# Value products from fp16 halves, with the softmax's division moved behind them

### What does this kernel compute?

```python
h = jnp.maximum(_layernorm(x, axis=-1), 0.0)
qkv = (h @ w_qkv).reshape(b, n, 3, H, hd).transpose(2, 0, 3, 1, 4)
q, k, v = (qkv[0], qkv[1], qkv[2])
attn = jnp.einsum('bhnd,bhmd->bhnm', q, k) * scale
attn = jnp.where(attn_mask[None, None] == 0, -jnp.inf, attn)      # attn_mask = adj
attn = jax.nn.softmax(attn, axis=-1)
o = jnp.einsum('bhnm,bhmd->bhnd', attn, v).transpose(0, 2, 1, 3).reshape(b, n, d)
o = o @ w_proj + b_proj
ln = (o - mu) * jax.lax.rsqrt(var + LN_EPS) * ln_gamma + ln_beta   # mu, var of o
x = x + o + ln
```

### What was edited?

v and the transposed probabilities are kept as two fp16 halves instead of fp32, and a value product is three fp16 products. ScalarE writes the high halves, VectorE subtracts them from PSUM for the low ones; this goes for each transposed half tile and for each unit of v. The probabilities are no longer multiplied by the reciprocal sums before they are transposed. Instead VectorE writes the reciprocals, repeated over 64 columns for each head, as fp32 (128 x 128 for each tile), TensorE transposes two such tiles for each chunk into the bank of `ps_o`, ScalarE copies them to `inv_b`, and VectorE multiplies `ps_o` by them into `o_f`. ScalarE and GpSimd split `o_f` into the halves that the output projection reads. VectorE now does a slot's filler result and statistics ahead of its two masks; the low halves of head 0 come between the masks, those of head 1 after them. In the slots with hidden rows, those are transposed after head 1's probabilities and the filler.

```diff
-        v = sb("v", [P, 2, TILES, 2 * P], F32)
+        v = sb("v", [P, 2, 2, TILES, 2 * P], F16)
-        pt = sb("pt", [P, 2, 2, TILES, 2 * P], F32)
+        pt = sb("pt", [P, 2, 2, 2, TILES, 2 * P], F16)
...
@@ TensorE: transposes, values, batch
-                pe.wait_ge(probs_ready, m + 1)
+                pe.wait_ge(exp_ready, m + 1)
...
-                    since(pe, ot_ready, n)
+                    since(pe, o_scaled, n)
+                    pe.wait_ge(inverted, 2 * n + 2)
+                    for i in range(2):
+                        turned = nc.tensor.transpose(ps_i[:, i * P:(i + 1) * P], inv_sum[:, n % 2, i, :], ident[:])
+                    turned.then_inc(inv_turned, 1)
...
-                    for h in range(2):
-                        col = (w % 2) * P + h * HD
-                        last = nc.tensor.matmul(ps_o[h * HD:(h + 1) * HD, :], v[:, w // 2, t, col:col + HD],
-                                                pt[:, c % 2, h, t, :], start=(t == 0), stop=(t == TILES - 1))
+                    for ve, pe_ in ((1, 0), (0, 1), (0, 0)):
+                        for h in range(2):
+                            col = (w % 2) * P + h * HD
+                            last = nc.tensor.matmul(ps_o[h * HD:(h + 1) * HD, :], v[:, w // 2, ve, t, col:col + HD],
+                                                    pt[:, c % 2, pe_, h, t, :], start=(t == 0 and ve == 1),
+                                                    stop=(t == TILES - 1 and ve == pe_))
...
+                    if behind:
+                        transposes(g - 1, 1)
+                    if here:
+                        do(here[0], 1, 2, b + here[1], None, ps_f[:])
                     if ht is not None:
                         for i in range(2):
-                            pe.wait_ge(pt_ready, 2 * (2 * (g - 1)) + i + 1)
+                            pe.wait_ge(pt_ready, 2 * (2 * (g - 1) + 1) + i + 1)
...
@@ VectorE
-            def normalise(g, h):
-                m = 2 * g + h + 1
-                dve.wait_ge(exp_ready, m)
-                nc.vector.reciprocal(inv_sum[:, h:h + 1], row_sum[:, h:h + 1]).then_inc(inverted, 1)
-                dve.wait_ge(inverted, m)
-                nc.vector.tensor_scalar(probs[:, h, :], probs[:, h, :], inv_sum[:, h:h + 1],
-                                        None, ALU.mult).then_inc(probs_ready, 1)
+            def invert_sums(g):
+                dve.wait_ge(exp_ready, 2 * g + 2)
+                since(dve, inv_turned, g // 2 - 1)
+                nc.vector.reciprocal(inv_sum[:, g // 2 % 2, g % 2, :].rearrange("p (h d) -> p h d", h=2),
+                                     row_sum[:, g % RING, :].unsqueeze(2).broadcast_to([P, 2, HD])).then_inc(inverted, 1)
+            def low_transposed(g, h, j, chunk):
+                c, col = j // 2 % 2, j % 2 * P
+                for half in range(2):
+                    tiles = slice(half * 4, half * 4 + 4)
+                    dve.wait_ge(pt_high, 2 * (2 * g + h) + half + 1)
+                    nc.vector.scalar_tensor_tensor(
+                        out=pt[:, c, 1, h, tiles, col:col + P], in0=ps_t[:, half, :, :], scalar=P_SCALE,
+                        in1=pt[:, c, 0, h, tiles, col:col + P], op0=ALU.mult, op1=ALU.subtract).then_inc(pt_ready, 1)
+            def scale_heads(n):
+                dve.wait_ge(heads_ready, n + 1)
+                dve.wait_ge(inv_ready, n + 1)
+                since(dve, ot_ready, n - 1)
+                nc.vector.scalar_tensor_tensor(out=o_f[:, n % 2, :], in0=ps_o, scalar=1.0 / P_SCALE,
+                                               in1=inv_b[:, n % 2, :], op0=ALU.mult,
+                                               op1=ALU.mult).then_inc(o_scaled, 1)
...
+                    if behind:
+                        invert_sums(g - 1)
+                    if s % 2 and g >= 5:
+                        scale_heads((g - 5) // 2)
                     if prior:
                         take(prior[0], b + prior[1], ps_f[:])
...
+                    mask_and_max(g, 0, s % TILES, first and s < TILES)
+                    if behind:
+                        low_transposed(g - 1, 0, j, chunk)
+                    mask_and_max(g, 1, s % TILES, first and s < TILES)
+                    if behind:
+                        low_transposed(g - 1, 1, j, chunk)
+                    if s in HT_AT and not last:
+                        for i in range(2):
+                            low_ht(b + 1, HT_AT[s] + i, ps_t[:, i].rearrange("p a n -> p (a n)"))
...
@@ ScalarE
+                    nc.scalar.activation(pt[:, c, 0, h, half * 4:half * 4 + 4, col:col + P], ps_t[:, half, :, :],
+                                         ACT.Copy, scale=P_SCALE).then_inc(pt_high, 1)
+            def copy_sums(n):
+                act.wait_ge(heads_ready, n + 1)
+                since(act, o_scaled, n - 1)
+                nc.scalar.activation(inv_b[:, n % 2, :], ps_i, ACT.Copy).then_inc(inv_ready, 1)
...
@@ GpSimd
+            def low_heads(n):
+                w, c = n // CHUNKS % PAIRS, n % CHUNKS
+                rows = slice(c * 2 * P, (c + 1) * 2 * P)
+                pool.wait_ge(ot_high, n + 1)
+                nc.gpsimd.tensor_tensor(ot_lo[:, w, rows], o_f[:, n % 2, :], ot_hi[:, w, rows],
+                                        ALU.subtract).then_inc(ot_ready, 1)
```

More of the change, by code:

```diff
@@ L37 @@
 OUT_OF_PSUM = 2.0 ** (ATT_LOG2 - H_SCALE_LOG2)
+P_SCALE = 2.0 ** 14
 MANT = 23
@@ L132, in build @@
         neg_max = sb("neg_max", [P, 2], F32)
-        row_sum = sb("row_sum", [P, 2], F32)
-        inv_sum = sb("inv_sum", [P, 2], F32)
+        row_sum = sb("row_sum", [P, RING, 2], F32)
+        inv_sum = sb("inv_sum", [P, 2, 2, P], F32)
+        inv_b = sb("inv_b", [P, 2, 2 * P], F32)
+        o_f = sb("o_f", [P, 2, 2 * P], F32)
         x_st = sb("x_st", [P, 2, 6], F32)
@@ L153, in build @@
             (ot_hi[:], "p a n -> p (a n)"), (ot_lo[:], "p a n -> p (a n)"), (probs[:], "p h n -> p (h n)"),
-            (v[:, 0], "p t n -> p (t n)"))]
+            (v[:, 0], "p e t n -> p (e t n)"))]
         w_part = sb("w_part", [P, KT], F32)
@@ L164, in build @@
         proj_scale = sb("proj_scale", [P, 1], I32)
-        adj_stage = pt[:].rearrange("p a h t n -> p (a h t n)").rearrange("p (t n) -> p t n", t=TILES)
+        adj_stage = pt[:].rearrange("p a e h t n -> p (a e h t n)").bitcast(F32).rearrange("p (t n) -> p t n", t=TILES)
         ps_s = psum("ps_s", [P, 2, N], F32)
         ps_t = psum("ps_t", [P, 2, 4, P], F32)
-        ps_o = psum("ps_o", [P, 2 * P], F32)
+        ps_h = psum("ps_h", [P, 2, 2 * P], F32)
+        ps_o, ps_i = ps_h[:, 0], ps_h[:, 1]
         ps_f = psum("ps_f", [P, HALF], F32)
@@ L203, in build @@
         inverted = sem("inverted")
-        probs_ready = sem("probs_ready")
+        inv_turned = sem("inv_turned")
+        inv_ready = sem("inv_ready")
         transposed = sem("transposed")
+        pt_high = sem("pt_high")
         pt_ready = sem("pt_ready")
         heads_ready = sem("heads_ready")
+        o_scaled = sem("o_scaled")
         ot_high = sem("ot_high")
@@ L211, in build @@
         done = {k: sem(f"{k}_done") for k in ("ht", "qk", "v", "proj")}
-        high = {k: sem(f"{k}_high") for k in ("ht", "qk")}
+        high = {k: sem(f"{k}_high") for k in ("ht", "qk", "v")}
         read = {k: sem(f"{k}_read") for k in ("ht", "qk", "v", "proj")}
@@ L447, in batch @@
                     scores(b, s)
+                    ht_before = None if last else HT_AT.get(s - 1)
                     if behind:
-                        transposes(g - 1, 0)
+                        transposes(g - 1, 0, None if ht_before is None else (b + 1) * TILES + ht_before + 1)
                     if here:
                         do(here[0], 0, 2, b + here[1], before, ps_f[:])
+                    if behind:
+                        transposes(g - 1, 1)
+                    if here:
+                        do(here[0], 1, 2, b + here[1], None, ps_f[:])
                     if ht is not None:
                         for i in range(2):
-                            pe.wait_ge(pt_ready, 2 * (2 * (g - 1)) + i + 1)
+                            pe.wait_ge(pt_ready, 2 * (2 * (g - 1) + 1) + i + 1)
                             h_transposes(b + 1, ht + i, x_next[:, ht + i, :], ps_t[:, i].rearrange("p a n -> p (a n)"))
[L456 to L463, removed]
                     if here:
@@ L541, in take @@
                     _, half, i = unit
-                    nc.vector.tensor_scalar(v[:, half, 2 * i:2 * i + 2, :], bank.rearrange("p (e n) -> p e n", e=2),
-                                            OUT_OF_PSUM, None, ALU.mult).then_inc(read[kind], 1)
+                    dve.wait_ge(high[kind], n)
+                    tiles = slice(2 * i, 2 * i + 2)
+                    nc.vector.scalar_tensor_tensor(
+                        out=v[:, half, 1, tiles, :], in0=bank.rearrange("p (e n) -> p e n", e=2), scalar=OUT_OF_PSUM,
```

(77 more changed lines are left out.)

7 lines of the change are left out of this document (1 added, 6 removed).

### What does the profiler show before the change?

The page is one execution under the profiler, slowest core; times in us unless marked ns, Lnnn a source line. Parts: engine busy times, 40 slices in busy tenths (PEclk is TensorE's granted clock), DMA queues, the critical chain, the costliest instruction groups (busy, mean ns, idle before and its releaser), DMA issues.

```text
span 4140.6 us, 79278 instructions
## 1 busy us (share of the span) xinstructions
PE 4068.8 (98%) x30720; PEld 2491.1 (60%) x30720; DVE 3046.9 (74%) x5662; ACT 2620.6 (63%) x4874; POOL 894.2 (22%) x1285
## 2 busy tenths in 40 slices
PE   5999999999999999999999999999999999999998
PEld 3665666656666565665656666566665666656664
DVE  6767777777777777777777777777767777677777
ACT  4766666666666666666666666666666656666664
POOL 3004022040221303213031130311204022040221
PEclk9999999999999999999999999999999999999999
DMA  3001010010100101000010000101001010010100
GB/s 140 1 1 52 11 39 24 1 62 1 44 19 6 57 1 44 19 29 34 1 47 16 34 29 1 49 14 34 29 1 49 14 39 24 1 62 1 40 13 21
DMA packets 56722, 114.92 MB, mean 28 GB/s; under 512 B 4768, under 2 KB 4768, under 8 KB 56352
## 3 DMA queue, kind: packets, MB, share of 16 engines
q1 hardware_dynamic: 56352, 109.86, 7.6%
HBM read 76.28 MB, written 33.55 MB: 27 GB/s over the span
## 4 chain that ended last, share of the span: by engine, by line
PE 94%; DVE 2%; ACT 2%; issue 1%; DMA 0%; POOL 0%; SPq 0%; DVEq 0%; POOLq 0%; ACTq 0%
PE ps_f L395 30%; PE ps_t L365 23%; PE ps_o L378 22%; PE ps_s L351 17%; ACT probs L730 1%; PE ps_t L435 1%; ACT pt L718 1%; DVE ps_s L506 1%; DVE probs L498 0%; DVE ht_lo L518 0%; PE ps_s L395 0%; ACT q_hi L708 0%; DVE q_lo L537 0%; DMA w_stage<-in_L_gnn_w_qkv 0%; DVE w_stage L684 0%
## 5 line engine op out<-in xcount | busy, mean ns | idle before, releaser
L718 ACT ACTIVATE pt<-ps_t 128x512 f32<-128x512 f32 x2048 | 1105.6, 593 | 996.0 <-PE ps_t L365 996.0
L506 DVE CUSTOM_DVE_ANT_0 ps_s<-ps_s,mask,score_scale 128x1024 f32<-128x1024 f32 x1024 | 1278.2, 1290 | 376.1 <-PE ps_s L351 370.0
L730 ACT ACTIVATE probs<-ps_s,neg_max 128x1024 f32<-128x1024 f32 x1024 | 1143.5, 1117 | 334.9 <-PE ps_t L365 320.7
L365 PE MATMUL ps_t<-ident,probs 128*128 128x128 f32 x8192 | 1103.2, 277 | 13.4 <-DVE ht_lo L518 5.3
L365 PEld LDWEIGHTS ps_t<-ident,probs 128*128 128x128 f32 x8192 | 908.0, 141 | 333.9 <-issue 257.3
L378 PE MATMUL ps_o<-pt,v 128*64 128x256 f32 x8192 | 996.8, 385 | 1.0 <-DVE ot_lo L513 1.0
L498 DVE TENSOR_SCALAR probs<-probs,inv_sum 128x1024 f32<-128x1024 f32 x1024 | 790.2, 772 | 35.8
L378 PEld LDWEIGHTS ps_o<-pt,v 128*64 128x64 f32 x8192 | 543.0, 136 | 393.8 <-issue 172.2
L496 DVE RECIPROCAL inv_sum<-row_sum 128x1 f32<-128x1 f32 x1024 | 167.9, 164 | 497.0 <-ACT probs L730 467.6
L816 POOL TENSOR_TENSOR o_aff<-o_mv,eps 128x1 f32<-128x1 f32 x128 | 28.0, 219 | 1893.4 <-DVE o_mv L550 1893.4
L351 PE MATMUL ps_s<-k_hi,q_lo 64*128 64x512 f16 x2048 | 393.9, 381 | 2.4 <-ACT probs L730 2.3
(11 more groups left out here) (106 smaller groups left out, 3879.8 us busy)
## 6 DMA issues: line engine op xcount, KB each, us to landing
xt<-in_x SPq DMA_DIRECT2D x128, 256.0 KB, 3.5
w_stage<-in_x SPq DMA_DIRECT2D x32, 1024.0 KB, 6.9
out<-xt SPq DMA_DIRECT2D x120, 256.0 KB, 2.0
pt<-in_adj SPq DMA_DIRECT2D x2, 2048.0 KB, 10.5
w_stage<-in_L_gnn_w_qkv SPq DMA_DIRECT2D x4, 768.0 KB, 8.3
out<-w_stage SPq DMA_DIRECT2D x8, 256.0 KB, 2.0
v<-in_L_gnn_w_proj SPq DMA_DIRECT2D x1, 1024.0 KB, 15.0
bias_b<-in_L_gnn_b_proj SPq DMA_DIRECT2D x1, 256.0 KB, 15.1
```

The lines of the kernel that those rows point to most:

```text
L365: last = nc.tensor.transpose(ps_t[:, half, i, :], probs[:, h, t * P:(t + 1) * P], ident[:])
L506: nc.vector.tensor_tensor_reduce(ps_s[:, h, :], ps_s[:, h, :], mask[:, j, :], score_scale[:], HUGE, ALU.add, ALU.min, neg_max[:, h:h + 1]) ...
L718: nc.scalar.activation(pt[:, c, h, half * 4:half * 4 + 4, col:col + P], ps_t[:, half, :, :], ACT.Copy).then_inc(pt_ready, 1)
L730: nc.scalar.activation(probs[:, h, :], ps_s[:, h, :], ACT.Exp, bias=neg_max[:, h:h + 1], scale=-1.0, accum_out=row_sum[:, h:h + 1]).then_i ...
```

### What were the times without the change?

| | value |
|---|---|
| median of 3 runs | 4141.69 us |
| the profiled execution's own time | 4142.37 us, span 4140.6 us |
| granted TensorE clock, mean | 0.999 |
| busy: TensorE matmul | 4068.8 us, 98% |
| busy: VectorE | 3046.9 us, 74% |
| busy: ScalarE | 2620.6 us, 63% |
| busy: GpSimd | 894.2 us, 22% |
| chain that ended last | TensorE 94% (`ps_f` 30, `ps_t` 23, `ps_o` 22, `ps_s` 17), VectorE 2%, ScalarE 2% |

### Did it help?

New time over old: 1.0261, so slower.

The changed kernel took 4250.49 us, the median of 4 runs (4247.07 to 4252.42), against 4142.01 us before: a ratio of 1.0261, with a 95% interval of 1.0245 to 1.0276. It is 108 us slower.

A forecast was written before the change was run, and what follows sets the result against it. TensorE was taken to bound the kernel (98% busy, 94% of the chain); its saving of 225 us gives 3915 us, and about 165 us given back to waits for VectorE makes 4080 us, range 3960 to 4190 us.

The forecast's parts named there:

- TensorE's saving: On TensorE's value products: four fp32 pairs of 0.47 us become three fp16 products each, 0.33 us, saving 0.56 us a slot.
- The two added transposes: On TensorE, two more transposes a chunk were to cost about 0.11 us a slot.
- TensorE alone: A slot set only by TensorE's work: about 7.35 us, 225 us less over 512 slots, 3915 us.
- The hand-over of the transposes' banks: Banks free for head 1 some 3.0 us after the scores, wanted at 2.7: TensorE waits about 0.3 us in most slots.
- The slots with hidden rows: Four slots whose hidden-row transposes now wait for head 1's low halves: TensorE waits about 1 us in each.
- what the waits for VectorE give back: TensorE's waits for VectorE together return 8 to 15 us a batch, 130 to 240 us; about 165 us in the sum.
- more in slots where VectorE also does statistics: TensorE's wait for the second transposes' bank exceeds about 0.3 us in slots with statistics on VectorE; no separate size given.
- the small operations: Unlisted minor VectorE work, counted in its busy time's growth from 3047 to about 3650 us; no separate size given.
- The way to be slower that was named: Every wait at its upper end plus 0.1 us a slot of handing over: VectorE's chain sets the slots, about 4190 us.

### Why was the prediction wrong?

The forecast was 4080 us, faster, and the kernel took 4250.49 us instead of 4142.01, slower by 2.6% (2.4 to 2.8%).

**The main cause.** A batch runs in 32 slots, one for each pair of heads and tile of 128 queries. In every second slot VectorE scales the heads' output, and the change puts this near the head of VectorE's in-order queue for the slot. It has to wait for the end of TensorE's value products and a copy on ScalarE. In the changed kernel's trace VectorE stands idle there for 0.47 us, while the result of the projection that TensorE has just ended and the layer norms' statistics, which could run, stand behind it. The slot's first mask then starts late (in one such slot of the trace 1.06 us later than in slots where nothing delays it). The low fp16 halves of head 0's transposed probabilities, which VectorE subtracts out of PSUM, come behind the mask, and TensorE waits 0.7 to 1.9 us for the bank that they hold, 168 us in all. This costs 1.0 us on average in each of eleven odd slots of a batch. With this one operation moved behind the statistics, and nothing else changed, the kernel took 4112.5 us: 138 us less than the change as it was made, and 0.7% faster than the kernel before (ratio 0.9927, interval 0.9910 to 0.9943). TensorE's waits for the bank fell to 40 us. So this place in the queue accounts for more than the whole loss of 108 us.

It does so together with a second thing that the change did: it moved the statistics from behind the masks to between the scaling and the first mask. The three odd slots of a batch with neither statistics nor a transpose of the next batch's hidden rows scale at the same place and took 7.75 us, as much as with the scaling moved, and even slots with statistics and no scaling lost nothing either. No run put the statistics back behind the masks, so what that would bring is open.

**TensorE's saving: right in kind, too large in size.** The prediction took four pairs of fp32 products at 0.47 us for twelve pairs of fp16 at 0.11 us, 0.56 us a slot saved. Measured, 1.88 us of products became 1.43, so 0.45 us: a pair took 0.119 us. The two added transposes for each pair of slots cost 0.2 us in odd slots, as forecast. With the low halves' subtractions left out, even slots took 7.32 us and odd ones without statistics 7.54 us, on the average 7.43, where 7.35 had been forecast for TensorE alone. But the forecast took that saving in all 512 slots, and that kernel took 3986.75 us, not 3915: besides the products, slots with hidden rows (8.31 us) and four odd ones with statistics (7.8 to 8.3 us) stay above it.

**The hand-over of the transposes' banks: right.** TensorE may write head 1's transposes only when the low halves of head 0 have been read out of the banks. This was to cost about 0.3 us in most slots. The even slots took 7.52 us with the low halves and 7.32 us without them: 0.2 us. The slots with hidden rows were to lose about 1 us each; they lost 0.4 us (8.74 against 8.31 us) and came out faster than before (9.13 us).

**The step that failed: what the waits for VectorE give back, 8 to 15 us a batch together, 165 us in the sum.** It held "about 0.3 us in most slots", "more in slots where VectorE also does statistics" and about 1 us in the four slots with hidden rows. VectorE's time was added up, and its order was looked at from the scores on, but not from the slot's start. The scaling of the heads, 0.42 us long, went into "the small operations" of that time; that the whole queue waits there for two other engines stands nowhere in the prediction. Against the kernel with the low halves' subtractions left out, the changed kernel took 264 us more (260.2 against 243.8 us a batch, 16.4 us), where 130 to 240 us, in the sum 165, had been forecast. With the scaling moved it was 126 us (7.7 us a batch), just below that range. So of the 170 us by which the forecast was off, 99 are in this term and 72 in what was to be TensorE's own time, 3986.75 instead of 3915 us. The second miss alone would already have made 4080 into 4152 us, no gain; with the first it is 4250 us.

**The reciprocal: wrong in size, and not the cause.** VectorE was to be busy for about 3650 us and was for 3794.3. The 128 x 128 reciprocal took 952 ns and 487 us in all, where the kernel before spent 168 us on its narrow ones. Made as 128 x 2 with a copy behind it, 0.17 and 0.23 us, it brought VectorE's time down to 3545.9 us, and gave back only 16 us of 4250, since VectorE then waited 0.93 instead of 0.47 us before the scaling. With the scaling moved as well, the same edit was worth 32 us, and the kernel took 4080.8 us, 1.5% faster than before. Made twice, the reciprocal cost 151 us for 458 us of work.

**The way to be slower that was named** (every wait at the upper end and 0.1 us a slot more of handing over, 4190 us) had VectorE's chain setting the slots, which is what happened, but in a third of the slots and for another reason: even slots showed no such growth (7.52 us).

What stays open: how the 138 us divide exactly between the idle time before the scaling and the slowing of a standardisation that ran beside GpSimd (0.97 instead of 0.53 us), since the move took away both. Half of it, 4.5 of 8.7 us a batch, came off in six odd slots that standardise nothing, where the slowing can't be at work; the slowing can have cost 35 us at most, an estimate from 0.43 us in five slots of each batch.

### What carries over to other kernels?

When work is added to an engine that runs in order, walk through its queue for one period and note at each entry what it waits for: an operation that waits for the end of another engine's stage belongs behind all that is ready, and its cost is the delay of what stands behind it, not its own 0.42 us. If making an operation shorter gives nothing, look whether the wait behind it grew by what was saved; here the narrow reciprocal and its copy were through 0.45 us earlier (0.50 instead of 0.95 us) and VectorE waited 0.46 us more. And a busy share near 90% isn't proof that the engine's work is too much: the same work in another order was 138 us faster.

### What did the runs show of the hardware?

- The reciprocal on VectorE took 164 ns for 128 x 1, 553 ns for 128 x 64 and 952 ns for 128 x 128: about 6.2 ns for each further element of a row, where the mask's 1286 ns for 1024 elements are 1.26 ns each and a copy of 128 x 128 took 0.23 us in all. The Trainium skill (VectorE: DVE Perf Modes, First, the fixed hardware budget) says that the reciprocal is an iterated division on the same pipe, with a repeat count of 8. The trace agrees that it costs several times as much an element, about 5 times the mask's, not 8 times.
- VectorE's `norm_t` (fp32, 128 x 512, from and to SBUF) took 0.53 us by itself and 0.97 us where GpSimd's 0.67 us subtraction started beside it, in the changed kernel at 1152.83 and 1152.85 us. The Trainium skill (GPSIMD Engine Reference, 1. Specifications) says that GpSimd's SBUF interfaces are shared with VectorE and contend with VectorE's 2-port modes and with its instructions that read two inputs from SBUF; the trace agrees that VectorE is slowed, by 0.43 us for that one, and doesn't show in which mode VectorE ran it. Of the 128 standardisations of the changed kernel, 75 took over 0.8 us, each beside work of GpSimd; with the scaling moved none did.
- fp16 products on two column tiles started every 0.060 us (24 in 1.43 us), 0.119 us a pair of 256 columns, where full-width products of 256 columns started every 0.11 us before the change. The fp32 products before took 0.47 us a pair, four times as much, so that three fp16 products in place of one saved a quarter. The weight loads of 64 columns took 110 ns, against 98 ns for 128 columns without column tiles.

```profile
L392 PEld LDWEIGHTS ps_h<-pt,v 128*64 128x64 f16 x12288 | 631.6, 110 | 129.0 <-issue 128.8
```

The Trainium skill (TensorEngine Tiling (Array Packing), Restrictions) says that column tiling switches off the fast weight load. The trace agrees with slower loads; that they are what makes a pair 0.119 us long was not tried.
